# Early preparation of the quantised feed forward inside the grouped attention, separate signals for its gate and up halves, and an f16 pair for the first attention's mix

### Which function is being tuned?

```python
x = x + L0_attn(layernorm(x)); x = x + L0_xattn(layernorm(x), ctx); x = x + L0_moe(layernorm(x))
x = x + L1_attn(layernorm(x)); x = x + L1_xattn(layernorm(x), ctx, ctx)
x = x + L1_ffn(layernorm(x))

def L1_ffn(z):                       # I = 1024, block 32 along the last axis
    gate = q_act(z) @ q_w(w_gate).T
    up = q_act(z) @ q_w(w_up).T
    return q_act(silu(gate) * up) @ q_w(w_down).T
# q_act: scale = 2 ** (floor(log2(max |x| of the block)) - 2); round x / scale to 3 fraction bits, clip to 7.5, times scale

# in L0_attn: attn_out = (softmax(q k) v) @ w_o, mem = poly(silu(q_mem @ mem_w1)) @ mem_w2
```

### Which lines change?

- The tensors and helpers of the quantised stage move into a class that is made before the grouped attention. In the grouped loop VectorE gathers the statistics of 14 tiles, finds the scales of the z of groups 0 and 1 and rounds the first; GpSimd does the powers and the multiplications of these; ScalarE normalises them. In the last two units TensorE turns the first z and the gate and up weights, through PSUM that the loop no longer uses, and ScalarE brings them in. The units of 64-row score tiles are left as they are.
- In the quantised stage the gate and up halves of a tile are two calls with a signal each. The gate half of a tile waits for the silu of the tile before, the up half for the product of the tile before. The turn of a hidden tile and its down projection are two calls with the next gate half between them.
- z of groups 2 and 3 is normalised by ScalarE (scale and bias) where VectorE did it (subtract and multiply).
- ScalarE writes the transposed mix of the first attention as f16 and VectorE writes the rest as a second f16 tile, in the attention loop; the splits in the feed stage on ScalarE, VectorE and GpSimd are gone.

```diff
@@ -171,7 +171,7 @@
                 with Scope(nc, top) as first:
                     feed_w = FeedWeights(first, T)
                     z = first.sb("z", [P, NT, D])
-                    mixT = first.sb("mixT", [P, NT, 2, C, P])
+                    mixT = [first.sb("mixT_" + n, [P, NT, 2, C, P], F16) for n in ("high", "low")]
                     layer0_attention(nc, top, T, X, ctx, K, tables, constants, loaded, ctx_loaded, cross_w, feed_w, z, mixT, att)
...
@@ -186,10 +186,12 @@
                         layer0_experts(nc, top, T, X, K, w13, w2, mixer_w, quant_w, loaded, ctx_loaded, att)
                 if 3 in parts:
                     layer1_mixer(nc, top, T, X, K, mixer_w, att)
-                if 4 in parts:
-                    layer1_grouped(nc, top, T, X, ctx, K, att)
-                if 5 in parts:
-                    layer1_quantised(nc, top, X, K, quant_w, tiles(out), stored, att)
+                with Scope(nc, top) as end:
+                    quantised = Quantised(end, quant_w)
+                    if 4 in parts:
+                        layer1_grouped(nc, top, T, X, ctx, K, att, quantised)
+                    if 5 in parts:
+                        layer1_quantised(nc, top, X, K, quantised, tiles(out), stored, att)
 
 
 class SharedSignals:
...
+
+    LARGEST = 7.5 * 2.0 ** -6
+
+    def __init__(self, sc, weights):
...
+        power(pool, r[:, 0, some], self.mv[:, some, 1], c[:, 1, some], c[:, 0, some])
+        pool.tensor_tensor(r[:, 1, some], self.mv[:, some, 0], c[:, 2, some], ALU.mult)
+        pool.drain()
+        pool.tensor_tensor(r[:, 1, some], r[:, 1, some], r[:, 0, some], ALU.mult).then_inc(rstds, 1)
+
+    def norm_tile(self, act, Xt, t):
+        j = t % TG
+        return act.activation(self.val[:, 0, j * D:(j + 1) * D], Xt[:, t, :], ACT.Identity,
+                              scale=self.rstd[:, 0, t:t + 1], bias=self.rstd[:, 1, t:t + 1])
+
+    def find_scale(self, dve, p):
+        sc_, inv = self.scale[:, p, 0, :], self.scale[:, p, 1, :]
+        dve.tensor_reduce(sc_, blocks_of(self.val[:, p, :]), AX.X, ALU.max, apply_absolute_value=True)
+        dve.drain()
+        dve.tensor_scalar(sc_.bitcast(I32), sc_.bitcast(I32), EXP_BITS, None, ALU.bitwise_and)
+        dve.drain()
+        dve.tensor_scalar(sc_, sc_, 16.0, 2.0 ** -120, ALU.mult, ALU.max)
+        dve.drain()
+        dve.tensor_scalar(inv.bitcast(I32), sc_.bitcast(I32), -1.0, float(254 << 23), ALU.mult, ALU.add).then_inc(self.scales, 1)
+
+    def relative(self, pool, n, p):
+        pool.wait_ge(self.scales, n)
+        pool.tensor_tensor(blocks_of(self.rel[:, p, :]), blocks_of(self.val[:, p, :]), wide_block(self.scale[:, p, 1, :]), ALU.mult).then_inc(self.rels, 1)
+
+    def round_off(self, dve, n, p, least):
+        dve.wait_ge(self.rels, n)
+        dve.scalar_tensor_tensor(self.q8[:, p, :], self.rel[:, p, :], self.LARGEST, least[:, 0:1].broadcast_to([P, MXI]),
+                                 ALU.min, ALU.max, saturate=False).then_inc(self.rounded, 1)
+
...
+            a = m * D + k * P if n < 2 else k * MXI + m * P
+            i = nc.tensor.transpose(ps[:, m * P:(m + 1) * P], self.wq[:, n, a:a + P], ident_b)
...
@@ -863,6 +951,11 @@
                                               wide(n), ALU.mult)
                     i.then_inc(normed, 1)
                     dve.drain().then_inc(mixes, 1)
+
+                def mix_low(t):
+                    wide = lambda a: a[:, t, :, :, :].rearrange("p n c t -> p (n c t)")
+                    dve.wait_ge(mixT_in, t + 1)
+                    dve.tensor_tensor(wide(mixT[1]), probT_ps[:, 0, :], wide(mixT[0]), ALU.subtract).then_inc(mixT_low, 1)
 
                 def weights_low(r):
...
@@ -927,6 +1020,7 @@
                         squares(t + 3)
                     if t + 2 < NT:
                         build_keys(t + 2)
+                    mix_low(t)
                     weights_low(t + RING)
                 dve.drain()
...
@@ -989,12 +1080,6 @@
                 pool.memset(cst[:, 0, :], -0.5)
                 pool.memset(cst[:, 1, :], 1e-6)
                 pool.drain()
-                pool.sem_inc(att.pool_began, 1)
-
-                def split_mix(g):
-                    for n in (1, 0):
-                        pool.wait_ge(m_highs, 2 * g + 2 - n)
-                        pool.tensor_tensor(m_low[:, g % 2, :, n], group(mixT, g)[:, :, n], m_high[:, g % 2, :, n], ALU.subtract).then_inc(m_lows, 1)
 
                 def low(dst, n, rows):
...
-                        pe.wait_ge(m_highs, 2 * g + 1)
                         k = 0
                         for a, b in pairs:
-                            if m == 0 and a:
-                                pe.wait_ge(m_lows if g else first_lows, 2 * g - 1 if g else 1)
                             for c in range(C):
-                                i = nc.tensor.matmul(chunk_ps[:, bank(m), :], w.mem1[b][:, c, m * P:(m + 1) * P], (m_high, m_low)[a][:, g % 2, :, 1, c, :],
+                                i = nc.tensor.matmul(chunk_ps[:, bank(m), :], w.mem1[b][:, c, m * P:(m + 1) * P], group(mixT[a], g)[:, :, 1, c, :],
                                                      start=k == 0, stop=k == 3 * C - 1)
                                 k += 1
                         i.then_inc(raws, 1)
-                    pe.wait_ge(m_lows if g else first_lows, 2 * g if g else 2)
                     if g:
...
                         build_keys(t + 2)
                     add(t // PT, t % PT)
+                    if t == 4:
+                        qz.deviations(pool, late_stats, 3, slice(0, TG), late_rstds)
+                    if t == 8:
+                        qz.relative(pool, 1, 0)
+                        qz.deviations(pool, late_stats, 4, slice(TG, 2 * TG), late_rstds)
+                    if t == 10:
+                        qz.restore(pool, 1, 0).then_inc(qz.zq, 1)
+                    if t == 12:
+                        qz.relative(pool, 2, 0)
+                        qz.deviations(pool, late_stats, 5, slice(2 * TG, 3 * TG), late_rstds)
                 pool.drain()
 
...
                         if not last or u + 2 < UN:
                             score(it, u + 2)
+                        if last and u == UN - 2:
+                            pe.wait_ge(qz.zq, 1)
+                            qz.turn_z(nc, turn_b, K["ident_b"])
+                        if last and u >= UN - 2:
+                            pe.wait_ge(shifted, at(it, UN, UN + u - (UN - 2)))
+                            qz.turn_weight(nc, score_b[:, u % 2, 0, :], 0, u % 2, K["ident_b"], wturned)
                         mix_values(it, u)
+                    if last:
+                        for k in range(2):
+                            qz.turn_weight(nc, score_b[:, k, 1, :], 1, k, K["ident_b"], wturned)
 
                 for it in range(NP - 1):
...
                         if not last or u + 2 < UN:
                             exponent(it, u + 2)
+                        if it == 3 or it == 5:
+                            g = it // 2 - 1
+                            if u == 0:
+                                act.wait_ge(late_rstds, g + 3)
+                                if g:
+                                    act.wait_ge(qz.rels, 1)
+                            i = qz.norm_tile(act, Xt, g * TG + u)
+                            if u == TG - 1:
+                                i.then_inc(qz.normed, 1)
+                        if last and u == UN - 2:
+                            act.wait_ge(qz.zTs, 1)
+                            act.activation(qz.zT[:, :, :], turn_b.rearrange("p (c t) -> p c t", c=C), ACT.Copy).then_inc(qz.zT_in, 1)
+                            weight_in(0, 0)
+                        if last and u == UN - 1:
+                            weight_in(0, 1)
+                            weight_in(1, 0)
+                            weight_in(1, 1)
 
                 for it in range(NP - 1):
                     steps(it)
...
+                def stats_of(t):
+                    dve.wait_ge(done, count(0, PT, t + 1) + 1)
+                    dve.bn_stats(qz.st[:, t, :], Xt[:, t, :])
+
+                def gather_stats(g):
+                    dve.drain()
+                    for t in range(g * TG, (g + 1) * TG):
+                        i = dve.bn_aggr(qz.mv[:, t, :], qz.st[:, t, :])
+                    i.then_inc(late_stats, 1)
+
...
+                        n = at_unit(it, u)
+                        if n == 0:
+                            dve.memset(qz.least[:, :], -qz.LARGEST)
+                        if n % 2 and 3 <= n <= 29:
+                            stats_of((n - 3) // 2)
+                        if n in (10, 18, 26):
+                            gather_stats((n - 10) // 8)
+                        if n == 17:
+                            dve.wait_ge(qz.normed, 1)
+                            qz.find_scale(dve, 0)
+                        if n == 20:
+                            qz.round_off(dve, 1, 0, qz.least)
```

(191 more changed lines are left out.)

147 lines of the change are left out of this document (37 added, 110 removed).

### Where does the old version spend its time?

One profiled execution on the slowest core, in us unless ns is written; L12 is line 12 of the kernel. 1 busy time (PEld: TensorE's weight loads), 2 busy tenths in 40 slices (PEclk: granted clock), 3 DMA queues, 4 the chain that ended last, 5 costly groups with the idle time before them and its releaser, 6 DMA issues. The chain is left out here.

```text
span 1420.4 us, 24485 instructions
## 1 busy us (share of the span) xinstructions
PE 1199.4 (84%) x9272; PEld 765.9 (54%) x9272; DVE 882.4 (62%) x1684; ACT 593.9 (42%) x1077; POOL 491.1 (35%) x443
## 2 busy tenths in 40 slices
PE   4688877899987899869999999999789688884666
PEld 2455554565554677636566566656456455552333
DVE  2677764524523476646776676665679756656874
ACT  2477765434422466523323333232123355543333
POOL 4666551232122000012323232233256632213774
PEclk8799986999999899969999999999889978885898
DMA  4112000000001022252212222222000000000000
GB/s 137 34 37 63 1 1 1 1 1 1 1 1 34 24 79 69 68 179 69 68 61 66 70 68 61 69 67 74 8 1 1 1 2 1 2 2 1 15 15 30
DMA packets 53207, 52.72 MB, mean 37 GB/s; under 512 B 26778, under 2 KB 38884, under 8 KB 53092
## 3 DMA queue, kind: packets, MB, share of 16 engines
q1 hardware_dynamic: 52344, 50.90, 11.7%
q10 hardware_dynamic: 748, 0.26, 0.1%
HBM read 48.79 MB, written 2.36 MB: 36 GB/s over the span
## 5 line engine op out<-in xcount | busy, mean ns | idle before, releaser
L1765 POOL TENSOR_TENSOR moe_h_low<-moe_hid,moe_h_high 128x512 f16<-128x512 f32 x96 | 111.9, 1165 | 283.3 <-ACT moe_h_high L1892 283.3
L1892 ACT ACTIVATE moe_h_high<-moe_hid 128x512 f16<-128x512 f32 x96 | 60.6, 632 | 240.5 <-DVE moe_hid L1972 240.5
L1968 DVE SCALAR_TENSOR_TENSOR moe_tmp<-moe_slot_ps,moe_sg 128x512 f32<-128x512 f32 x96 | 66.1, 689 | 96.1 <-ACT moe_sg L1887 49.3
L1796 PE MATMUL moe_slot_ps<-moe_z_high,w_high 128*128 128x512 f16 x384 | 114.7, 380 | 0.7 <-DVE moe_tmp L1968 0.7
L1796 PE MATMUL moe_slot_ps<-moe_z_high,w_low 128*128 128x512 f16 x384 | 114.7, 380 | 0.0
L1796 PE MATMUL moe_slot_ps<-moe_z_low,w_high 128*128 128x512 f16 x384 | 114.5, 380 | 0.0
L1805 PE MATMUL moe_out_ps<-w_high,moe_h_high 128*128 128x256 f16 x384 | 104.7, 273 | 1.0 <-POOL moe_h_low L1765 1.0
L1805 PE MATMUL moe_out_ps<-w_high,moe_h_low 128*128 128x256 f16 x384 | 104.7, 273 | 0.0
L1805 PE MATMUL moe_out_ps<-w_low,moe_h_high 128*128 128x256 f16 x384 | 104.7, 273 | 0.0
L336 POOL TENSOR_TENSOR rr<-rr,cst 128x32 f32<-128x32 f32 x16 | 87.2, 5450 | 2.6 <-issue 0.5
L1972 DVE TENSOR_TENSOR moe_hid<-moe_tmp,moe_spread 128x512 f32<-128x512 f32 x96 | 66.5, 692 | 16.6 <-issue 9.2
(11 more groups left out here) (368 smaller groups left out, 3040.6 us busy)
## 6 DMA issues: line engine op xcount, KB each, us to landing
moe_spread<-moe_routes SPq DMA_DIRECT2D x64, 192.0 KB, 2.7
moe_spread<-moe_routes SPq DMA_DIRECT2D x64, 128.0 KB, 2.8
moe_spread<-moe_routes SPq DMA_DIRECT2D x64, 64.0 KB, 2.6
x_up_raw<-in_L_ffn_w_dram SPq DMA_DIRECT2D x16, 192.0 KB, 2.8
x_up_raw<-in_L_ffn_v_dram SPq DMA_DIRECT2D x16, 192.0 KB, 3.4
x_down_raw<-in_L_ffn_w_dram SPq DMA_DIRECT2D x8, 384.0 KB, 3.3
X<-in_x_dram SPq DMA_DIRECT2D x4, 512.0 KB, 9.3
feed_raw<-in_L_attn_mem_w_dram SPq DMA_DIRECT2D x4, 512.0 KB, 6.5
```

The costliest lines, as they stand in the source:

```text
L1765: pool.tensor_tensor(h_low[:, b, :], hid[:, b, :], h_high[:, b, :], ALU.subtract).then_inc(lows, 1)
L1796: i = nc.tensor.matmul(slot_ps[:, b, x, :], ws[:, c, x, chunk_at(n)], zs[:, it % 2, c, :], start=k == 0, stop=k == 3 * C - 1)
L1892: act.activation(h_high[:, n % 2, :], hid[:, n % 2, :], ACT.Copy).then_inc(highs, 1)
L1968: dve.scalar_tensor_tensor(tmp[:, b, :], slot_ps[:, b, 1, :], H_SCALE / W_SCALE, sg[:, b, :], ALU.mult, ALU.mult).then_inc(taken, 1)
```

### What were the times without the change?

| | |
|---|---|
| time, median of three executions | 1424.43 us (1421.41 to 1429.71) |
| time of the profiled execution | 1422.25 us |
| its span | 1420.4 us |
| granted TensorE clock, mean | 0.915 of full speed |
| PE busy | 1199.4 us, 84% |
| DVE busy | 882.4 us, 62% |
| ACT busy | 593.9 us, 42% |
| POOL busy | 491.1 us, 35% |
| first instruction of the quantised stage | 1283.21 us |

### Faster or slower?

Faster: a run takes 2.9% less time than it did.

The changed kernel took 1384.26 us, the median of four executions (1380.0 to 1387.82), against 1425.41 us (1421.41 to 1429.71) before: a ratio of 0.971, interval 0.9669 to 0.975. It is faster by about 41 us. In two later sets, each beside the kernel before on one chip, it took 1391.13 us (ratio 0.9767, 0.9746 to 0.9788) and 1391.18 us (0.9773, 0.9752 to 0.9794). The gain is thus 32 to 41 us, and a difference of up to 7 us between sets says nothing. A product is VectorE's multiplication of silu(gate) by up, one for each of the 16 tiles.

The account below looks back on a forecast made before the run. The change was taken to act mostly on the last stage, the quantised feed forward, held by a ring behind its first product. Sum: 1424.4 - 16 + 1.5 - 14 + 3 = about 1399 us, range 1389 to 1411.

Parts of the forecast that it names:

- the first product: Start of the quantised last stage: first product about 5.5 us after the stage's start instead of 21.7, removing 16 us.
- the ring: Last stage behind its first product: most silu waiting and all VectorE normalising go, 24.1 us together, counted as 14.
- the loop's cost: Grouped attention: 45.7 us of VectorE idle time exceeds roughly 13 us added work, but scales in lumps lose 3 us.
- a chain over TensorE and GpSimd: Last stage: restore, turn, copy and down come close behind VectorE, so only 14 of 24.1 us are counted.
- the last weights: End of the grouped attention: bringing them in after the last unit gives back about 1.5 us.
- The first attention: First feed stage starts about 1 us earlier without its split; the last attention tiles give that back, waiting for the low half.

### Why was the prediction wrong: right about the first product, too small on the ring, too large on the loop's cost?

The main cause of the outcome is in the last stage, in two parts. The work that opens it was done within the attention before it, and its gate half no longer waits for VectorE's product of the tile before. With the early preparation alone the kernel took 1404.9 us against 1424.5 us, 19.5 us less. With one signal for gate and up put back, in the old order of calls, the changed kernel took 1409.8 us against 1391.2 us on one chip, 18.6 us more; on another chip it took 1404.1 us, 12.3 us more than the changed kernel with only the normalising put back on VectorE (1391.9 us). Either difference has an interval of some 6 us to each side. On that other chip the 19.5 and the 12.3 us add up to 32 us, and in the later sets the whole change was worth 32 to 33 us.

**The first product.** VectorE multiplies the silu of gate by up, tile by tile; the forecast said that the preparation brings the first such product from 21.7 us after the stage's start to 5.5, for 16 us. It came after 4.0 us, and after 3.7 to 4.0 us in two more traces of the same kernel and one with more side work in the grouped loop. This step was right and 1.6 us too small: the gate half started 0.7 us after the stage's first instruction.

**The ring.** In the kernel before, gate and up of a tile waited for the product of the tile before, the silu for both, and the next product for the silu: a ring. The forecast gave 14 us of the 24.1 that VectorE spent idle for the silu or on normalising, since a chain over TensorE and GpSimd would come close behind. This term was mis-sized, and it is the failed step. The stretch from the first to the last product went from 98.0 to 77.1 us, by 20.9 us, and was 77.2, 77.2 and 77.5 us in three more traces. The chain behind VectorE did not bind: VectorE's idle time in the stretch fell from 23.4 to 8.4 us, that for the silu from 16.8 to 0.5 us, its busy time from 74.6 to 68.7 us, its products came 4.42 us apart without a gap in most units, and GpSimd, at about 3.8 us of work in each such unit, still idled 0.63 us before its multiplication.

GpSimd's timeline in the changed kernel shows that wait, in brackets, before the multiplication by the inverse scale:

```profile
1301.56 1.91 POOL L381 TENSOR_TENSOR q_quant<-q_q,q_scale 128x1024 bf16<-128x1024 fp8e4 x1
1304.11 1.91 POOL L372 TENSOR_TENSOR q_rel<-q_val,q_scale 128x1024 f32<-128x1024 f32 x1 [0.63 <-DVE q_scale L368]
```

Part of the 20.9 us is the clock's. The closed ring holds matmuls, and its length went with the granted clock. Here is the stretch from first to last product of the kernel before and of the kernel with the preparation alone, both with the ring closed, then of the changed kernel (columns: start and end, length, busy us and count of PE, PEld, DVE, ACT, POOL, granted clock, DMA share, GB/s):

```profile
1304.90:1402.90 98.00, 65.68 (x368) 36.19 (x368) 74.58 (x109) 33.40 (x43) 64.08 (x34) 0.85 0.05 17
```

```profile
1289.10:1379.50 90.40, 57.60 (x374) 33.96 (x372) 73.44 (x107) 35.18 (x45) 61.60 (x36) 0.95 0.05 18
```

```profile
1283.60:1360.70 77.10, 56.68 (x377) 32.03 (x381) 68.71 (x100) 40.72 (x53) 61.26 (x37) 0.99 0.06 21
```

In all five traces with the ring closed, whichever engine normalised, the stretch was 98.8, 98.0, 95.9, 93.0 and 90.4 us at clocks of 0.84, 0.85, 0.89, 0.92 and 0.95. Opening it is thus worth 13 us at the highest of these clocks, about the forecast's 14, and 21 us at that of the trace from which the forecast was worked out.

**How the ring's gain divides.** Nearly all of it is the split's, that is, of the two signals with their order of calls: undoing it cost 18.6 us on one chip, and the product stretch grew to 93.0 and 98.8 us in two traces. Putting the normalising back on VectorE lengthened that stretch to 81.1 and 81.2 us, by about 4 us, though its instructions took 7.3 us: off VectorE, it left two scale instructions waiting beside GpSimd, 1.57 us each instead of 0.25, and VectorE's busy time differed by 4.5 us only. The time of the whole kernel did not show even that (1390.35 against 1391.18 us). With the ring closed the same move bought nothing: at clocks of 0.84 and 0.85 VectorE then waited 24.5 us for the silu instead of 16.8. An engine that waits in a ring is not made faster by taking work from it; the ring must be opened first.

**The grouped loop.** The forecast counted 3 us lost to lumps of added work in VectorE's order, in the attention that now holds the preparation, and 1.5 us for the last weights. In the first trace the stage took 158 us instead of 161, so there this term missed by 7 us, as much as the ring's. Its length went with the granted clock. Six traces, in this order: the kernel before, the kernel with the f16 mix alone, the changed kernel, the changed kernel with the normalising on VectorE again, the changed kernel a second time, and, on the same chip as that, the changed kernel with the statistics and most of the scale work in the loop done twice:

```profile
1122.20:1283.20 161.00, 127.97 (x1584) 83.35 (x1584) 100.70 (x160) 80.21 (x98) 51.17 (x50) 0.83 0.01 1
```

```profile
1122.00:1287.90 165.90, 135.40 (x1584) 88.28 (x1584) 100.64 (x160) 80.34 (x98) 51.20 (x51) 0.79 0.01 2
```

```profile
1121.40:1279.60 158.20, 123.15 (x1624) 82.92 (x1624) 110.56 (x196) 88.02 (x112) 61.74 (x68) 0.89 0.01 2
```

```profile
1122.50:1293.10 170.60, 139.30 (x1624) 91.43 (x1624) 110.88 (x196) 88.48 (x111) 61.65 (x68) 0.79 0.01 2
```

```profile
1125.30:1286.30 161.00, 127.58 (x1624) 84.83 (x1624) 111.01 (x196) 88.07 (x112) 61.71 (x68) 0.86 0.01 2
```

```profile
1121.10:1287.90 166.80, 128.34 (x1624) 85.50 (x1624) 120.18 (x218) 88.34 (x112) 61.69 (x68) 0.85 0.01 2
```

The first two have no preparation in the loop. At a like clock the others were 1 to 5 us longer (170.6 against 165.9 us at 0.79; 165.3 us at 0.83 and 162.5 us at 0.84 in further traces against 161.0 us at 0.83), about what was forecast; the added work itself was 9.9 us of VectorE's busy time (110.6 against 100.7 us), not the 13 of the forecast. Doing 9.6 us of VectorE's added work twice moved the kernel's time by 0.9 us only, but its trace has this stage 5.8 us longer than the changed kernel's at nearly the same clock, so it does not show the work to be free. The term was not disproved: the profiled execution of the first set had a good clock in this stage. Why it was granted is open, and whether the 1 to 5 us come from VectorE's order or from ScalarE's and TensorE's share was not tried.

**The first attention.** The forecast let the f16 mix cancel out. That came true in the time, 1422.2 against 1424.5 us with it alone, but not by the way it named. It said that the attention's last tiles would give back the 1 us that the feed stage gains without its split. The feed stage was 219.0 to 219.4 us long in nine traces with the f16 mix and 221.4 and 221.5 us in the two without, so 2 us were gained there, and the attention's last tiles did not take them back. With the mix alone the cross attention started 5.5 us earlier than in the kernel before, and then ran at a clock of 0.58 instead of 0.78 for its first 25 us, so that the experts began where they had begun. The Trainium skill, in "TensorE: Matmul & The Clock Gate", "What's actually happening", says that the throttled state is the default and that activity releases it. The rows agree as far as they go: more of the stage's opening, full of small waits, ran at the lower of the two levels (1.2 GHz). They do not show why the same code kept the clock behind the f32 mix, with TensorE busy for about the same share of it (17.7 against 18.5 of 25 us): in one trace of the changed kernel the cross attention started at 452.7 us, only 1.2 us ahead of the earlier of the two with the f32 mix, and still took 161.6 us to the experts, so the start alone does not decide it.

**The sum.** In the first trace the kernel gained more than forecast by 1.6 us at the first product, 6.9 us in the ring, 7.3 us in the grouped loop and 0.8 us ahead of it; with the 2.2 us by which the trace before stood below 1424.4, that leads from the 1399 us of the forecast to the 1380 us of this execution. In the two later traces of 1391 us the first product and the ring gained the same, but the grouped stage was 0 and 4.3 us longer than before, the stages ahead of it 3.1 and 1.4 us and the stretch behind the last product 4.0 and 1.6 us. So against the trace before the ring's 7 us were missing from the forecast each time, and the other 7 us from 1391 to 1384.3 us are not separated from scatter between sets.

### What carries over to other kernels?

Where two results of one engine are used at different times, give each its own signal and let each wait only for the reader of its own buffer: here that, with the order of calls that goes with it, opened a ring of matmul, silu and product and was worth 12 to 19 us of 1410. Size such a gain from the busiest engine's work in the stretch (68.7 us of the 77.1 that were left), and only then look for a second chain, with the idle time of its engines as proof. Take the closed ring's length at more than one granted clock before counting on it: it was 90 to 99 us. Take work from an engine after its ring is open, and do the opening chain of a stage in the idle time of the stage before: that moved the first product by 17.6 us.

### What did the runs show of the hardware?

- Some of VectorE's instructions are held while GpSimd multiplies. In the changed kernel a scale instruction of 32 columns (TENSOR_SCALAR), which took 0.18 to 0.26 us elsewhere, took 1.57 us while GpSimd's multiplication ran from 1301.56 to 1303.47 us, and the next row followed its end:

```profile
1301.94 1.57 DVE L364 TENSOR_SCALAR q_scale<-q_scale 128x32 int32<-128x32 int32 x1
...
1303.59 0.18 DVE L366 TENSOR_SCALAR q_scale<-q_scale 128x32 f32<-128x32 f32 x1
```

  In the kernel before, four 256-column instructions of the normalising took 1.38 us with GpSimd idle and 3.66 us beside its multiplications. The maximum over 1024 columns (TENSOR_REDUCE) was not held: it took 1.21 us beside one. The Trainium skill, in "SBUF — State Buffer", "SBUF: two separate sides", calls the port pair that VectorE and GpSimd share an exclusive lock that whoever starts first keeps for its whole instruction; the rows of the held instructions agree. The normalising on ScalarE took 0.59 us a tile.
- The granted clock of a stage can go with what ran before it: the first 25 us of the cross attention had a clock of 0.78 in the two traces with the f32 mix and of 0.58 in all nine with the f16 mix, and it took 155.5 us to the experts in the two and 161.5 to 161.6 us in eight of the nine, with the same code in this stretch.
- A stretch that VectorE paces kept its length (77.1 to 77.5 us) while the granted clock of TensorE went from 0.99 to 0.93; one kernel with the ring closed took 93.0 us at 0.92 and 98.8 us at 0.84. How much a stretch varies with the clock was here itself a sign of whether TensorE stood in its chain.
